# Feed-forward: weight pieces by groups of steps, rows loaded first, inverse root as a power

### What does this kernel compute?

```python
def _layernorm(x, axis=-1, eps=1e-05):
    m = jnp.mean(x, axis=axis, keepdims=True)
    v = jnp.var(x, axis=axis, keepdims=True)
    return (x - m) / jnp.sqrt(v + eps)

# x: (16, 256, 512), i.e. 4096 rows of 512; inner width H = 2048
h = jax.nn.gelu(jnp.einsum('lne,he->lnh', x, proj1) + proj1_bias, approximate=False)
out = jnp.einsum('lnh,eh->lne', h, proj2) + proj2_bias
...
x = x + jnp.tanh(g_ffn[1]) * _L1_ffn_ref(_layernorm(x, axis=-1), ...)
```

### Which lines change?

The pieces of both weights are now groups of four steps of the inner width, in turn: w1 for steps 0 to 3, w2 for steps 0 to 3, w1 for steps 4 to 7, and so on. The first rows are the first transfer issued, then piece 0, the identity, piece 1 and the other constants. TensorE waits for the identity alone before it turns, for piece 0 before the first hidden step, and for each later piece at the step that uses it. ScalarE splits pieces 0 and 1 ahead of the first chunk and pieces 2 to 7 inside it; VectorE subtracts pieces 0 and 1, the first of them ahead of the normalization's last step, and the addition of the bias to the rows of chunk 0 moves behind the turning. The inverse root by three Newton turns on VectorE (12 small instructions) becomes one addition on VectorE and one power on GpSimd, in every chunk.

```diff
@@ -1952,7 +1952,7 @@
         x_sb = sb("x_sb", [P, 2, TC, D])
         xn = sb("xn", [P, TC, D])
         stats, mv, rstd = sb("stats", [P, TC, 6]), sb("mv", [P, TC, 2]), sb("rstd", [P, TC])
-        root = [sb(f"root{n}", [P, TC]) for n in range(3)]
+        var, power = sb("var", [P, TC]), sb("power", [P, TC])
         xt_hi, xt_lo = sb("xt_hi", [P, 2, FC, CH], F32R), sb("xt_lo", [P, 2, FC, CH], F32R)
         h_f = sb("h_f", [P, 2, CH])
         h_hi, h_lo = sb("h_hi", [P, 2, CH], F32R), sb("h_lo", [P, 2, CH], F32R)
@@ -1963,6 +1963,7 @@
         hb = [bank("hb0"), bank("hb1")]
         ob = [bank(f"ob{t}") for t in range(TC)]
 
+        id_loaded, power_set, root_done = sem("id_loaded"), sem("power_set"), sem("root_done")
         c_loaded, w_loaded, w_hid = sem("c_loaded"), [sem(f"w_loaded{n}") for n in range(4)], sem("w_hid")
         w_lod, w_lod_pool = sem("w_lod"), sem("w_lod_pool")
         gate_done, bias_done, link_done = sem("gate_done"), sem("bias_done"), sem("link_done")
@@ -1971,19 +1972,21 @@
         h_ready, gelu_done, h_hid, h_lod = sem("h_ready"), sem("gelu_done"), sem("h_hid"), sem("h_lod")
         o_ready, o_done = sem("o_ready"), sem("o_done")
 
-        consts = [(ident[:], identity), (b1_sb[:], b1), (b2_sb[:], b2), (gate_t[:], gate)]
-
-
-        W2_STEPS = 4
-        pieces = [(w1[:, c:c + 1], w1_hi[:, c:c + 1], w1_lo[:, c:c + 1]) for c in range(FC)]
-        pieces += [(w2[:, h:h + W2_STEPS], w2_hi[:, h:h + W2_STEPS], w2_lo[:, h:h + W2_STEPS]) for h in range(0, HC, W2_STEPS)]
-
-        ROOM = (0, 1, 2, 1, 2, 1, 1, 1)
+        consts = [(b1_sb[:], b1), (gate_t[:], gate), (b2_sb[:], b2)]
+
+
+
+        STEPS = 4
+        pieces = []
+        for h in range(0, HC, STEPS):
+            cols = slice(h * P, (h + STEPS) * P)
+            pieces += [(w1[:, :, cols], w1_hi[:, :, cols], w1_lo[:, :, cols]), (w2[:, h:h + STEPS], w2_hi[:, h:h + STEPS], w2_lo[:, h:h + STEPS])]
+
+        SPLIT = {0: 2, 1: 3, 3: 4, 6: 5, 8: 6, 10: 7}
 
         def raw(n):
-            a = pieces[n][0].shape[1]
-            rows = (xn[:].rearrange("p t d -> p (t d)"), w_raw[:], x_sb[:, 1].rearrange("p t d -> p (t d)"))[ROOM[n]]
-            return rows.rearrange("p (a b) -> p a b", a=a)
+            rows = w_raw[:] if n not in (1, 2) else (x_sb[:, 1] if n == 1 else xn[:]).rearrange("p t d -> p (t d)")
+            return rows.rearrange("p (a b) -> p a b", a=STEPS)
 
         def low_done(eng, n):
 
@@ -1994,8 +1997,9 @@
 
-        NORM = {2: 0, 3: 1, 4: 2, 5: 3, 6: 4}
+        NORM = {2: 0, 3: 1, 5: 2, 6: 3}
         TURN = {7 + c: c for c in range(FC)}
+        LINKS = 4
 
         def all_chunks(eng, first, chunk):
 
@@ -2012,20 +2016,27 @@
 
         @block.sync
         def _(sp):
+            def load_rows(n, b):
+                sp.dma_start(x_sb[:, b], x_in[bass.ds(n * CH, CH), :].rearrange("(t p) d -> p t d", p=P)).then_inc(x_loaded[b], 16)
+
+            def load(n):
+                sp.dma_start(raw(n), pieces[n][0]).then_inc(w_loaded[n % 4], 16)
+
+            load_rows(0, 0)
+            load(0)
+            sp.dma_start(ident[:], identity).then_inc(id_loaded, 16)
+            load(1)
             for dst, src in consts:
                 sp.dma_start(dst, src).then_inc(c_loaded, 16)
-            def load_rows(n, b):
-                sp.dma_start(x_sb[:, b], x_in[bass.ds(n * CH, CH), :].rearrange("(t p) d -> p t d", p=P)).then_inc(x_loaded[b], 16)
-
-            for n, (src, _, _) in enumerate(pieces):
-                if ROOM[n] in ROOM[:n]:
-                    low_done(sp, max(k for k in range(n) if ROOM[k] == ROOM[n]))
-                sp.dma_start(raw(n), src).then_inc(w_loaded[n % 4], 16)
-                if n == 2:
-                    load_rows(0, 0)
-                if n == 5:
-                    low_done(sp, 4)
-                    load_rows(1, 1)
+            low_done(sp, 0)
+            load(3)
+            low_done(sp, 1)
+            load_rows(1, 1)
+            sp.wait_ge(t_ready, FC)
+            load(2)
+            for n in range(4, len(pieces)):
+                low_done(sp, n - 1)
+                load(n)
             with sp.Fori(1, CHUNKS // 2) as i:
                 for b in range(2):
                     sp.wait_ge(x_stored[b], 16 * i)
@@ -2063,24 +2074,25 @@
                     if j == HC - 1:
                         mm.then_inc(o_ready, 1)
 
-            pe.wait_ge(c_loaded, 16 * len(consts))
+            pe.wait_ge(id_loaded, 16)
 
             def first():
                 for c in range(FC):
                     turn(0, c)
-                for n in range(FC):
-                    low_done(pe, n)
+                low_done(pe, 0)
                 hidden(0, 0, 0)
 
             def chunk(i, b, last, is_first=False):
                 n = 2 * i + b
                 for j in range(HC):
                     if j + 1 < HC:
+                        if is_first and (j + 1) % STEPS == 0:
+                            low_done(pe, 2 * ((j + 1) // STEPS))
                         hidden(n, b, j + 1)
                     elif not last:
                         hidden(n + 1, 1 - b, 0)
-                    if is_first and j % W2_STEPS == 0:
-                        low_done(pe, FC + j // W2_STEPS)
+                    if is_first and j % STEPS == 0:
+                        low_done(pe, 2 * (j // STEPS) + 1)
                     out(n, j)
                     if j in TURN and not last:
                         turn(n + 1, TURN[j])
@@ -2089,9 +2101,6 @@
 
         @block.scalar
         def _(act):
-            act.wait_ge(c_loaded, 16 * len(consts))
-            nc.scalar.activation(gate_t[:], gate_t[:], ACT.Tanh).then_inc(gate_done, 1)
-
             def split(n):
                 act.wait_ge(w_loaded[n % 4], 16 * (n // 4 + 1))
                 nc.scalar.copy(pieces[n][1], raw(n)).then_inc(w_hid, 1)
@@ -2101,11 +2110,12 @@
                 nc.scalar.copy(xt_hi[:, b, c], tb[c % 2][:]).then_inc(xt_hid, 1)
 
             def first():
-                for n in range(FC):
-                    split(n)
+                split(0)
+                act.wait_ge(c_loaded, 16 * len(consts))
+                nc.scalar.activation(gate_t[:], gate_t[:], ACT.Tanh).then_inc(gate_done, 1)
+                split(1)
                 for c in range(FC):
                     turned(0, 0, c)
-                split(FC)
 
             def chunk(i, b, last, is_first=False):
                 n = 2 * i + b
@@ -2117,8 +2127,8 @@
                     nc.scalar.copy(h_hi[:, j % 2], h_f[:, j % 2]).then_inc(h_hid, 1)
                     if j - 1 in TURN and not last:
                         turned(n + 1, 1 - b, TURN[j - 1])
-                    if is_first and j % W2_STEPS == 1 and j + W2_STEPS < HC:
-                        split(FC + 1 + j // W2_STEPS)
+                    if is_first and j in SPLIT:
+                        split(SPLIT[j])
                 act.wait_ge(o_done, TC * n + 2 * TC)
                 act.dma_start(x_out[bass.ds(n * CH, CH), :].rearrange("(t p) d -> p t d", p=P), x_sb[:, b]).then_inc(x_stored[b], 16)
 
@@ -2128,14 +2138,33 @@
 
         @block.gpsimd
         def _(pool):
-            for n in range(2, len(pieces)):
+            nc.gpsimd.memset(power[:], -0.5).then_inc(power_set, 1)
+            pool.wait_ge(power_set, 1)
+
+            def root(n):
+                pool.wait_ge(link_done, LINKS * n + 3)
+                pool.nop(nofuse=True)
+                nc.gpsimd.tensor_tensor(rstd[:], var[:], power[:], ALU.pow).then_inc(root_done, 1)
+
+            def split(n):
                 pool.wait_ge(w_hid, n + 1)
                 nc.gpsimd.tensor_tensor(pieces[n][2], raw(n), pieces[n][1].bitcast(F32), ALU.subtract).then_inc(w_lod_pool, 1)
+
+            def chunk(i, b, last, is_first=False):
+                if is_first:
+                    split(2)
+                    split(3)
+                if not last:
+                    root(2 * i + b + 1)
+                if is_first:
+                    for n in range(4, len(pieces)):
+                        split(n)
+
+            all_chunks(pool, lambda: root(0), chunk)
 
         @block.vector
         def _(dve):
             V = nc.vector
-            LINKS = 2 + ROOT_LINKS + 1
 
             def low(out, raw_in, hi):
                 return V.tensor_tensor(out, raw_in, hi.bitcast(F32), ALU.subtract)
@@ -2145,10 +2174,6 @@
             V.memset(credit[:, 1:2], 0.0).then_inc(xt_lod, 2)
             V.memset(credit[:, 2:3], 0.0).then_inc(o_done, TC)
             V.memset(credit[:, 3:4], 0.0).then_inc(h_lod, 2)
-            dve.wait_ge(c_loaded, 16 * len(consts))
-            dve.wait_ge(gate_done, 1)
-            V.tensor_scalar(b2_sb[:], b2_sb[:], gate_t[:, 0:1], None, ALU.mult).then_inc(bias_done, 1)
-            dve.wait_ge(bias_done, 1)
 
             def normalize(i, b, part):
                 n = 2 * i + b
@@ -2165,10 +2190,12 @@
                     for t in range(TC):
                         l = V.bn_aggr(mv[:, t], stats[:, t])
```

(27 more changed lines are left out.)

### What does the profiler show before the change?

How to read it: one execution, slowest core, us unless ns; L and a number is a source line. 1 busy time by engine, 2 the same in 40 slices (tenths; PEclk the granted TensorE clock), 3 DMA queues, 4 the chain that set the end, 5 groups by cost and what they waited for, 6 DMA issues and landing times. The chain is left out here.

```text
span 3891.4 us, 70414 instructions
## 1 busy us (share of the span) xinstructions
PE 3609.7 (93%) x23276; PEld 3119.7 (80%) x23276; DVE 2287.1 (59%) x5703; ACT 1838.1 (47%) x4718; POOL 1541.7 (40%) x1517
## 2 busy tenths in 40 slices
PE   8999999999999995999999947998899779999999
PEld 7999999998888895999999935666666457777777
DVE  6666666566666664766767657888888342222221
ACT  5445545544444442555555515777777532222222
POOL 3333333534343343665656535666666320000000
PEclk9999999999999997999999978999999789999999
DMA  6555555325555543566666641111111030000000
GB/s 216 189 201 207 210 205 193 109 103 208 204 204 206 204 161 137 221 231 236 231 236 238 232 162 45 51 56 56 53 55 38 19 110 22 22 22 22 22 22 22
DMA packets 225060, 523.42 MB, mean 135 GB/s; under 512 B 12401, under 2 KB 25202, under 8 KB 220290
## 3 DMA queue, kind: packets, MB, share of 16 engines
q1 hardware_dynamic: 118402, 297.01, 21.5%
q10 hardware_dynamic: 96224, 190.92, 13.3%
q0 software_dynamic: 10272, 33.63, 2.6%
HBM read 270.39 MB, written 251.13 MB: 134 GB/s over the span
## 5 line engine op out<-in xcount | busy, mean ns | idle before, releaser
L674 POOL TENSOR_SCALAR a_prob<-a_prob,a_rinv 128x256 f32<-128x256 f32 x512 | 472.6, 934 | 866.6 <-DVE a_rinv L857 866.6
L621 ACT ACTIVATE a_prob<-a_prob,a_low_bias 128x256 f32<-128x256 f32 x512 | 256.5, 502 | 449.7 <-DVE a_low_bias L848 449.7
L1175 DVE TENSOR_TENSOR e_w_lo<-e_w_raw,e_w_hi 128x1024 fp32r<-128x1024 f32 (+1 forms) x316 | 381.7, 1249 | 42.6 <-ACT e_w_hi L1133 42.4
L2141 DVE TENSOR_TENSOR f_h_lo<-f_h_f,f_h_hi 128x512 fp32r<-128x512 f32 x128 | 92.1, 720 | 459.7 <-ACT f_h_hi L2117 459.7
L1081 PE MATMUL e_gb<-e_xt_hi,e_w_hi 128*128 128x256 f32 x1248 | 355.3, 285 | 5.8 <-DVE e_xt_lo L1175 5.8
L1082 PE MATMUL e_gb<-e_xt_lo,e_w_hi 128*128 128x256 f32 x1248 | 355.1, 284 | 0.0
L1083 PE MATMUL e_gb<-e_xt_hi,e_w_lo 128*128 128x256 f32 x1248 | 355.0, 284 | 0.0
L1065 POOL TENSOR_TENSOR e_act_hi<-e_act_f,e_zeros 128x256 fp32r<-128x256 f32 x156 | 233.8, 1499 | 281.7 <-DVE e_act_f L1195 281.7
L421 PE MATMUL a_pj<-a_xt,a_wq_hi 128*128 128x256 f32 x1024 | 312.5, 305 | 15.8 <-DVE a_v_lo L707 14.6
L2115 ACT ACTIVATE f_h_f<-f_hb,f_b_sb 128x512 f32<-128x512 f32 x128 | 88.2, 689 | 487.4 <-PE f_hb L2040 427.6
L423 PE MATMUL a_pj<-a_xt,a_wq_lo 128*128 128x256 f32 x1024 | 291.5, 285 | 0.0
(11 more groups left out here) (343 smaller groups left out, 11271.1 us busy)
## 6 DMA issues: line engine op xcount, KB each, us to landing
e_w_raw<-in_w_gate SPq DMA_DIRECT2D x41, 2048.0 KB, 7.9
x_sorted<-a_blank ACTq DMA_DIRECT2D x42, 1792.0 KB
y_sorted<-a_blank ACTq DMA_DIRECT2D x42, 1792.0 KB
e_w_raw<-in_w_out SPq DMA_DIRECT2D x41, 1024.0 KB, 5.3
e_xg<-x_sorted SPq DMA_DIRECT2D x41, 512.0 KB, 8.4
y_sorted<-e_y_sb SPq DMA_DIRECT2D x39, 512.0 KB, 2.8
xt_rows<-a_xt SPq DMA_DIRECT2D x16, 1024.0 KB, 4.8
a_xt<-xt_rows SPq DMA_DIRECT2D x16, 1024.0 KB, 5.0
```

The lines of the kernel that those rows point to most:

```text
L621: e = nc.scalar.activation(prob[:, u % 4, t], prob[:, u % 4, t], ACT.Exp, bias=low_bias[:, u % 2, t:t + 1], scale=-1.0, accum_out=rsum[:, ...
L674: p = nc.gpsimd.tensor_scalar(prob[:, u % 4, t], prob[:, u % 4, t], rinv[:, u % 2, t:t + 1], None, ALU.mult)
L1175: return nc.vector.tensor_tensor(out, raw, hi.bitcast(F32), ALU.subtract)
```

### How long did it take before?

| | before |
|---|---|
| median of three runs | 3895.44 us |
| the profiled execution, its own time | 3893.17 us |
| its span in the profile | 3891.4 us |
| last matmul of the attention ahead of it starts | 3105.24 us |
| first matmul of the first hidden step starts | 3144.22 us |
| TensorE busy from 3163 to 3230 us | 67.00 of 67.00 us |
| TensorE busy from 3230 to 3880 us | 644.04 of 650.00 us |
| granted clock from 3100 to 3144, 3144 to 3163, 3163 to 3230 us | 0.58, 0.85, 1.00 |

### What was expected?

TensorE was taken to bound the feed-forward from the first hidden matmul on. That matmul was to come 13 us earlier, 9 from load order and shorter chain, 4 from idle GpSimd, giving 3882.3 us, range 3878.0 to 3889.0.

### What happened to the run time?

New time over old: 0.9959, so close to no change.

The kernel after takes 3876.85 us (median of six runs, 3873.83 to 3878.64), the kernel before beside it 3892.94 us (six runs, 3891.99 to 3897.93). The ratio is 0.9959 with a 95% interval of 0.9947 to 0.9970: faster by 0.41%, or 16.1 us. The forecast was 3882.3 us, in a range of 3878.0 to 3889.0.

A forecast was written before the change was run, and what follows sets the result against it.

The forecast's parts named there:

- Rows issued first: Ahead of the first hidden matmul: rows issued at about 3110 land near 3115.5, where before they landed at 3125.71 behind three pieces.
- the order of loads and the shorter chain: Path from the first transfer to the first hidden matmul: 9 us of the 13 us by which that matmul comes earlier.
- The normalization takes 1.91 us instead of 6.12: Last normalization step of the first chunk: with no GpSimd subtraction beside it, it ends near 3124.3; worth 4 us.
- The power hides behind the cast of piece 0: First chunk's inverse root: variance ends near 3119, and GpSimd's power has until 3122.3, since VectorE first subtracts piece 0.
- the turns ran in idle time: Later chunks: the Newton turns ran in VectorE's idle time, so removing them gives nothing.
- The later pieces come in time: Inside chunk 0: piece 2 is ready before hidden step 4; pieces 3 to 7 take some 11 us each against 22 per pair.
- The prediction's way to end slower: Late splits through the single buffer stall TensorE 5.6 us at each of three groups: 17 us against 13 gained, 3899 us.
- the end of the sum: Behind the first hidden matmul: TensorE has hardly an idle microsecond, so all the change can take away lies ahead of it.

### Why was the prediction right in direction and too small?

**The main cause of the result** is the shorter path to the first hidden matmul, 34.28 us before and 20.96 us after, counted from the stage's first transfer: 13.3 us. That matmul is the first to multiply normalized and turned rows by the first weight, and from there on TensorE is nearly always busy. The prediction said 13, and its parts hold:

- *Rows issued first are there at about 5.5 us instead of 15.8.* Measured 5.7 us. By itself this is worth nothing: the kernel before with only the rows moved to the front had its first hidden matmul 3.2 us later and took 3893.46 us against 3890.72, a difference that the scatter of the runs covers. What differs in the kernel after is that the first piece is all that the first hidden step needs, that VectorE does the statistics ahead of the pieces, and that only one piece is ahead of the normalization. The prediction's 9 us for "the order of loads and the shorter chain" were right as a sum. The order of loads alone does not bring them; the shorter chain alone was not run.
- *The normalization takes 1.91 us instead of 6.12 once GpSimd is idle, worth 4.* It took 1.91 us. With a 3.83 us subtraction on GpSimd put beside it in the kernel after, it took 5.19 us, and the first hidden matmul came 3.2 us later. The Trainium skill, in "SBUF — State Buffer", section "SBUF: two separate sides", says that VectorE in a two-port mode and GpSimd take a shared pair of ports by an exclusive lock for the whole instruction. The traces agree that VectorE is held until GpSimd is done: of the four instructions one took 3.82 us and ended 0.3 us after GpSimd's, and the other three took 0.54 us each. In which mode these instructions ran they do not show.
- *The power hides behind the cast of piece 0.* It was done 0.4 us before VectorE began that piece. With the Newton turns put back, the first hidden matmul came 0.67 us later, and in that one execution the later chunks took no longer: the turns ran in idle time, as forecast.
- *The later pieces come in time.* They did; TensorE was busy for all of 3163 to 3230 us in both kernels. The prediction's way to end slower, TensorE stalling because the pieces pass one buffer too late, did not come about.

**The step that failed** is the end of the sum. The prediction took it that nothing moves behind the first hidden matmul, since TensorE had hardly an idle microsecond there. From that matmul to the last it took 740.19 us before and 735.36 after, 4.8 us less. 4.2 of these come from where two groups of operands lie in SBUF, the turned rows and the high and low halves of the hidden layer's output. The prediction put a change of their place at nothing without a word. With both put back to 32 bytes past a multiple of 64 bytes by an unused 16-byte tile, the kernel after took 739.54 us from first to last matmul; with them moved to a multiple of 64 in the kernel before, by allocating one of the root's tiles last, it took 735.16, 5.0 us less, and the whole kernel 3885.37 us against 3890.72. The mean distance of two matmuls was 233.6 ns in the one place and 232.1 to 232.2 ns in the other, over 3072 matmuls. The change did this by replacing three small tiles by two. Why the place sets the pace is not shown by any run here.

The remaining 0.65 us are not fully explained. At the start the first matmuls run at a granted clock of half its full level (1.2 of 2.4 GHz): twelve distances of 0.43 us before, seven after. Five fewer at some 0.19 us each would be 1.0 us, so that some 0.3 us were lost again at a place that is not known. The timelines show the end of that stretch, first the kernel before:

```profile
3149.05 0.63 PE L2040 MATMUL f_hb<-f_xt_hi,f_w_lo 128*128 128x512 f32 x1
...
3149.48 0.59 PE L2038 MATMUL f_hb<-f_xt_hi,f_w_hi 128*128 128x512 f32 x1
...
3149.90 0.39 PE L2039 MATMUL f_hb<-f_xt_lo,f_w_hi 128*128 128x512 f32 x1
```

The kernel after:

```profile
3136.87 0.63 PE L2049 MATMUL f_hb<-f_xt_hi,f_w_hi 128*128 128x512 f32 x1
...
3137.30 0.59 PE L2050 MATMUL f_hb<-f_xt_lo,f_w_hi 128*128 128x512 f32 x1
...
3137.72 0.40 PE L2051 MATMUL f_hb<-f_xt_hi,f_w_lo 128*128 128x512 f32 x1
```

The full level came 3.5 us after the first hidden matmul (3137.72 against 3134.18), where before it came 5.7 us after it (3149.90 against 3144.22). TensorE had idled 19.0 us ahead of the turning, and 32.1 us before. The length of that idle stretch is not the whole reason: with the subtraction put beside the normalization TensorE idled 22.2 us, and the full level came 5.7 us after the first hidden matmul, as late as before.

The base was off as well: the forecast started from 3895.44 us, the median of three runs, while six runs gave 3892.94 and 26 runs 3890.72. Of the 5.45 us between forecast and measured time, 2.50 are this base and 2.95 a gain of 16.1 us instead of 13.1. The forecast gain taken off 3892.94 gives 3879.8, and off 3890.72 it gives 3877.6, 0.7 us from the measured time: whole times of a few runs, which spread over 4.8 us in the kernel after, can't tell a gain of 13 us from the 18.1 that the two profiled executions show. That the step failed is shown by the lengths inside the stage.

### What carries over to other kernels?

When a diff adds or drops small tiles ahead of operands that TensorE streams for hundreds of microseconds, compare the addresses of those operands modulo 64 bytes before you call the rest of the kernel unchanged; here that was worth 0.6% of the distance between matmuls. A load issued earlier gains only if the engine that uses it is free to take it: look at the order of instructions on that engine together with the order of the transfers. Where GpSimd and VectorE work side by side on SBUF, price each VectorE instruction both ways, alone and behind GpSimd's, by rows of the same form.

### What did the runs show of the hardware?

- fp32r matmuls of 512 columns, back to back with their weight loads, started 233.6 ns apart with the turned rows (streamed in the hidden layer's matmuls) and the halves of the hidden layer's output (loaded as weights in the output's matmuls) at 32 bytes past a multiple of 64, and 232.0 to 232.2 ns apart with both at a multiple; the granted clock was 1.00 in both. The addresses come from the sizes of the tiles in the source. Only the remainders 0 and 32 were tried. With the hidden halves alone at 32, and the turned rows 64 bytes further on, the mean was 232.9.
- Of four VectorE instructions of 128x512 elements, 0.54 us each, the one that met a subtraction of 128x2048 elements on GpSimd took 4.75 us in the kernel before and 3.82 us beside the shorter subtraction put into the kernel after. It ended 0.3 us after GpSimd's instruction both times.
- One instruction of 128x4 elements on VectorE took 1.86 us instead of 0.17 while GpSimd subtracted 128x2048 elements; the 128x512 statistics that ran beside the same subtraction took 2.47 us for four, as they do with GpSimd idle.
- The three stages ahead, the same code in all these kernels, ended with their last matmul anywhere from 3101.4 to 3111.6 us in eight profiled executions. A few microseconds of this kernel can't be read from whole times of a few runs, and were read here inside the stage.
